# Set-up of a two-layer graph network: ScalarE scales half of adj, column order of the first square, spacing of R's powers, row sums for the bias

**Trace summary.** One profiled execution on the slowest core, in us unless ns is written; L12 is line 12 of the kernel. 1 busy time (PEld: TensorE's weight loads), 2 busy tenths in 40 slices (PEclk: granted clock), 3 DMA queues, 4 the chain that ended last, 5 costly groups with the idle time before them and its releaser, 6 DMA issues.

```text
span 409.4 us, 5526 instructions
## 1 busy us (share of the span) xinstructions
PE 394.5 (96%) x2025; PEld 332.3 (81%) x2025; DVE 281.2 (69%) x812; ACT 132.3 (32%) x333; POOL 92.6 (23%) x84
## 2 busy tenths in 40 slices
PE   7999999999999999999999999999999999999855
PEld 6688867989878988887889878978898798996445
DVE  6979574766875785479427865793278666895792
ACT  5442323232131335433213354232133432334310
POOL 2200002204401532023215350232253700311000
PEclk9999999999999999999999999999999999999986
DMA  7900000000002300000232032002320420000022
GB/s 237 334 2 0 2 2 0 2 0 2 1 27 79 100 2 1 0 2 0 79 90 90 0 104 104 0 2 77 101 80 1 104 103 2 0 2 1 0 104 102
DMA packets 15533, 19.83 MB, mean 48 GB/s; under 512 B 1809, under 2 KB 9361, under 8 KB 15506
## 3 DMA queue, kind: packets, MB, share of 16 engines
q1 hardware_dynamic: 13410, 14.16, 10.2%
q0 software_dynamic: 1664, 5.25, 4.6%
q10 hardware_dynamic: 432, 0.07, 0.1%
HBM read 11.08 MB, written 8.39 MB: 48 GB/s over the span
## 4 chain that ended last, share of the span: by engine, by line
PE 85%; DVE 7%; issue 4%; ACT 2%; DMA 1%; POOL 1%; POOLq 0%
PE bank L442 24%; PE bank L444 23%; PE bank L443 23%; PE bank L705 2%; PE bank L607 2%; PE bank L731 1%; PE bank L537 1%; DVE X L1217 1%; DMA lr<-in_alpha 1%; POOL X L365 1%; PE bank L663 1%; PE bank L467 1%; PE bank L665 1%; PE bank L717 1%; DVE Mf L1220 1%
## 5 line engine op out<-in xcount | busy, mean ns | idle before, releaser
L1217 DVE TENSOR_TENSOR X<-bank,X 128x128 f32<-128x128 f32 (+2 forms) x96 | 36.0, 375 | 53.5 <-ACT B2h L901 29.6
L442 PE MATMUL bank<-Zh,Vh 128*128 128x384 f32 x192 | 65.9, 343 | 0.5 <-DVE B2l L1217 0.5
L444 PE MATMUL bank<-Zh,Vl 128*128 128x384 f32 x192 | 64.7, 337 | 0.0
L443 PE MATMUL bank<-Zl,Vh 128*128 128x384 f32 x192 | 64.7, 337 | 0.0
L917 ACT ACTIVATE Vh<-bank 128x512 fp32r<-128x512 f32 x48 | 28.3, 598 | 87.7 <-PE bank L444 87.3
L442 PE MATMUL bank<-MT_hi,x0h 128*128 128x512 f32 x128 | 52.2, 408 | 0.0
L444 PE MATMUL bank<-MT_hi,x0l 128*128 128x512 f32 x128 | 50.8, 397 | 0.0
L443 PE MATMUL bank<-MT_lo,x0h 128*128 128x512 f32 x128 | 50.6, 396 | 0.0
L1217 DVE TENSOR_TENSOR Vl<-bank,Vh 128x512 fp32r<-128x512 f32 x32 | 22.1, 690 | 35.2 <-ACT Vh L917 35.2
L442 PEld LDWEIGHTS bank<-Zh,Vh 128*128 128x128 f32 x192 | 36.1, 188 | 3.8 <-DVE B2l L1217 2.5
L901 ACT ACTIVATE B<-bank 128x128 f32<-128x128 f32 x64 | 17.7, 276 | 65.2 <-PE bank L444 65.2
(11 more groups left out here) (273 smaller groups left out, 799.4 us busy)
## 6 DMA issues: line engine op xcount, KB each, us to landing
X<-in_x SPq DMA_DIRECT2D x4, 1024.0 KB, 8.0
x_rows<-X SPq DMA_DIRECT2D x12, 256.0 KB, 2.3
out<-X SPq DMA_DIRECT2D x3, 1024.0 KB, 4.4
A<-in_adj SPq DMA_DIRECT2D x4, 256.0 KB, 4.2
y_rows<-yf SPq DMA_DIRECT2D x2, 512.0 KB
out<-X SPq DMA_DIRECT2D x1, 512.0 KB, 2.8
out<-X SPq DMA_DIRECT2D x2, 256.0 KB, 2.2
rows<-x_rows,gidx POOLq DMA_INDIRECT x12, 3.6
```

What stands on the lines that cost most here:

```text
L442: pe.matmul(o, ah, bh, start=start, stop=False)
L443: pe.matmul(o, ah, bl, start=False, stop=False)
L444: return pe.matmul(o, al, bh, start=False, stop=stop)
L1217: return dve.tensor_tensor(o, x_, y_, op)
```

**Timings so far.**

| | us |
|---|---|
| median of 3 runs (lowest, highest) | 411.63 (410.56, 412.43) |
| the profiled execution, its own time | 411.25 |
| its span in the profile | 409.4 |
| PE busy | 394.5 (96%) |
| DVE busy | 281.2 (69%) |
| ACT busy | 132.3 (32%) |
| POOL busy | 92.6 (23%) |
| mean granted TensorE clock, share of full speed | 0.987 |

**Reference program.**

```python
def first_layer(x0, adj, alpha, w, d, fc_w, fc_b):   # x0 = relu(layernorm(x))
    h = einsum('bnd,ed->bne', x0, fc_w) + fc_b
    alph = sigmoid(alpha)[:, None]
    w_eff = w * clip(d, 0, 1) @ w.T
    dt = 1 / 8
    for _ in range(8):
        ax = einsum('nm,bmd->bnd', adj, h)
        h = h + dt * (alph * 0.5 * (ax - h) + h @ w_eff - h + x0)
    return h

x = x + first_layer(relu(layernorm(x)), adj, ...)
h = relu(layernorm(x))
x = x + attention(h, W_lin, W_val, a, W_out, adj, src, dst)
```

**Change tried.** Four parts, all in the set-up. (1) ScalarE scales adj's tiles 1 and 3 (`scaled`), VectorE tiles 0 and 2; VectorE still adds the diagonal to all four. All four tiles are transposed before the matmul of R, and ScalarE's copies come in another order. (2) The square's first two columns go tile by tile (t outer, c inner) instead of column by column. (3) R's powers 1 to 8 are spread differently: 1, 2 and 3 behind tiles 1, 2 and 3, then 4 and 5 as before, then 6, 7 and 8 inside the square's columns 2 and 3; the stack's columns are laid out as fc_w, fc_b, R, and powers 1 and 8 take only the first 129 of 257 columns (R itself is kept in slot 1's last 128 columns, which power 1 does not write). (4) The row for M squared comes from M's row sums, which VectorE takes (`setup_sums`, four reductions of 128x512) and splits into a high and a low part (`setup_ones`), so that `setup_bias_first` has 9 matmuls for 17; the row in question then arrives as two, and `setup_ccols` writes its coefficient twice.

```diff
--- before
+++ after
@@ -121,7 +121,7 @@
...
             onesr = sb("onesr", [P, N], F32R, middle_scope)
-            rowsel = sb("rowsel", [P, POW, 4], F32R, middle_scope)
+            rowsel = sb("rowsel", [P, 1 + NT, 4], F32R, middle_scope)
             urow = sb("urow", [Q * BLOCKS, N], F32, middle_scope)
...
@@ -144,7 +144,8 @@
...
 
-        wT, wTd, R = feat[:, 0, :], feat[:, 1, :], feat[:, 2, :]
+        wT, wTd = feat[:, 0, :], feat[:, 1, :]
+        R = stack[:, 1, D + 1:2 * D + 1]
         zt = vv[:, :, :].rearrange("p b e -> p (b e)")
...
@@ -161,6 +162,7 @@
...
         hm = tiny[:, 16:16 + 2 * HEADS]
+        sums1 = tiny[:, 28:28 + NT]
         logb = lr[:, 3 * P + 64:3 * P + 64 + ET * GH].rearrange("p (t b) -> p t b", t=ET)
...
@@ -176,7 +178,7 @@
...
 
-        names = """ld_alpha ld_w ld_stack ld_cols ld_idx ld_l1 ld_a vv_free sel_clear iota_done sig_done m_step m_done m_hi
+        names = """ld_alpha ld_w ld_stack ld_cols ld_idx ld_l1 ld_a vv_free sel_clear u1_step iota_done sig_done m_step m_part m_done m_hi
             m_lo mt_mm mt_hi mt_lo z_step r_mm r_sb st_mm st_sb zt_done zt_mm zk_hi zk_lo
...
@@ -280,7 +282,7 @@
...
             sp.dma_start(stack[:, 0, 0:D], fc_w).then_inc(S.ld_stack, 16)
-            sp.dma_start(stack[:, 0, 2 * D:2 * D + 1], fc_b.rearrange("(p o) -> p o", o=1)).then_inc(S.ld_stack, 16)
+            sp.dma_start(stack[:, 0, D:D + 1], fc_b.rearrange("(p o) -> p o", o=1)).then_inc(S.ld_stack, 16)
             sp.wait_ge(S.ld_alpha, 16)
...
@@ -451,11 +453,9 @@
...
                 pe.transpose(PZ[0][:, 0:P], wraw[:, 0, :], ident[:, :]).then_inc(S.r_mm, 1)
-                setup_transposes(2, 3)
+                setup_transposes(2, NT)
                 pe.wait_ge(S.r_sb, 3)
                 pe.matmul(PZ[0][:, P:2 * P], wTd, wT, start=True, stop=True).then_inc(S.r_mm, 1)
-                setup_transposes(3, NT)
-                setup_power(1)
 
...
@@ -464,7 +464,8 @@
...
                     pe.wait_ge(S.st_sb, i - 1)
-                pe.matmul(PZ[1][:, 0:2 * D + 1], R, stack[:, i - 1, :], start=True, stop=True).then_inc(S.st_mm, 1)
+                n = D + 1 if i in (1, STEPS) else 2 * D + 1
+                pe.matmul(PZ[1][:, 0:n], R, stack[:, i - 1, 0:n], start=True, stop=True).then_inc(S.st_mm, 1)
 
...
@@ -482,8 +483,8 @@
...
                     for t in range(NT):
-                        if j == 2 and t % 2 == 0 and (c == 2 or t == 0):
-                            setup_power(6 + t // 2 if c == 2 else 8)
+                        if j == 2 and (t == 2 or (c == 3 and t == 0)):
+                            setup_power(6 if c == 2 else 7 + t // 2)
                         if j == 3 and c == 0:
...
@@ -492,15 +493,14 @@
...
 
-                for c in range(2):
-                    for t in range(NT):
-                        if c == 0:
-                            pe.wait_ge(S.mt_hi, t + 1)
+                for t in range(NT):
+                    pe.wait_ge(S.mt_hi, t + 1)
+                    pe.wait_ge(S.m_lo, t + 1)
+                    for c in range(2):
                         pe.matmul(PL[c][:, :], Mh[:, t, c, :], M1h[:, t, :], start=(t == 0), stop=False)
-                        if c == 0:
-                            pe.wait_ge(S.m_lo, t + 1)
                         pe.matmul(PL[c][:, :], Ml[:, t, c, :], M1h[:, t, :], start=False, stop=False)
-                    setup_power(2 + c)
+                    if t:
+                        setup_power(t)
                 for c in range(2):
...
@@ -528,14 +528,10 @@
...
                 pe.wait_ge(S.tb_step, 4)
-                pe.wait_ge(S.mt_lo, 2 * NT)
-                n = 0
-                for j, parts in enumerate(([onesr[:, :]], [M1h, M1l], [M2h, M2l])):
-                    for m in parts:
-                        for t in range(NT if j else 1):
-                            rhs = m[:, t, :] if j else onesr[:, :]
-                            mm = pe.matmul(PL[0][0:4, :], rowsel[:, j, :], rhs, start=(n == 0), stop=(n == 4 * NT))
-                            n += 1
+                pe.matmul(PL[0][0:4, :], rowsel[:, 0, :], onesr[:, :], start=True, stop=False)
+                for m in (M1h, M1l):
+                    for t in range(NT):
+                        mm = pe.matmul(PL[0][0:4, :], rowsel[:, 1 + t, :], m[:, t, :], start=False, stop=(m is M1l and t == NT - 1))
                 mm.then_inc(S.tb_mm, 1)
...
@@ -1023,21 +1019,23 @@
...
                 act.activation(small[:, 16:16 + NT], small[:, 0:NT], ACT.Sigmoid).then_inc(S.sig_done, 1)
+                scaled(1)
                 high(0)
+                scaled(3)
                 high(1)
...
                 act.activation(wTd, PZ[0][:, 0:P], ACT.Copy, scale=small[:, 20:21]).then_inc(S.r_sb, 1)
+                turned(0)
+                turned(1)
                 high(2)
...
                 act.activation(R, PZ[0][:, P:2 * P], ACT.Copy, scale=DT).then_inc(S.r_sb, 1)
-                turned(0)
+                turned(2)
                 high(3)
-                turned(1)
+                turned(3)
                 stack_copy(1)
-                turned(2)
-                turned(3)
                 stack_copy(2)
...
@@ -1045,8 +1043,8 @@
...
                 stack_copy(6)
+                square_copy(2, 2)
                 stack_copy(7)
-                square_copy(2, 2)
                 x0_round(0, 0)
...
@@ -1056,6 +1054,11 @@
...
 
+            def scaled(t):
+                act.wait_ge(S.m_step, 1)
+                act.wait_ge(ld_adj[t], 16)
+                act.activation(Mf[:, t, :, :], A[:, t, :].rearrange("p (q c) -> p c q", c=NT), ACT.Copy, scale=scol_col[:, t:t + 1]).then_inc(S.m_part, 1)
+
             def high(t):
...
@@ -1066,7 +1069,8 @@
...
                 act.wait_ge(S.st_mm, i)
-                copy(stack[:, i, :], PZ[1][:, 0:2 * D + 1]).then_inc(S.st_sb, 1)
+                n = D + 1 if i in (1, STEPS) else 2 * D + 1
+                copy(stack[:, i, 0:n], PZ[1][:, 0:n]).then_inc(S.st_sb, 1)
 
...
@@ -1493,19 +1497,21 @@
...
                 ts(ident[:, :], idgrid, 0.0, None, ALU.is_equal).then_inc(S.id_done, 1)
-                ts(stack[:, 0, D:2 * D], idgrid, 0.0, None, ALU.is_equal).then_inc(S.r_sb, 1)
+                ts(stack[:, 0, D + 1:2 * D + 1], idgrid, 0.0, None, ALU.is_equal).then_inc(S.r_sb, 1)
 
...
 
-                for t in range(NT):
-                    if t == 0:
-                        dve.wait_ge(S.m_step, 1)
-                    dve.wait_ge(ld_adj[t], 16)
-                    ts(Mf[:, t, :, :], A[:, t, :].rearrange("p (q c) -> p c q", c=NT), scol_col[:, t:t + 1], None, ALU.mult).then_inc(S.m_step, 1)
-                    dve.wait_ge(S.m_step, 2 + t)
+                dve.wait_ge(S.m_step, 1)
+                for t in range(NT):
+                    if t % 2 == 0:
+                        dve.wait_ge(ld_adj[t], 16)
+                        ts(Mf[:, t, :, :], A[:, t, :].rearrange("p (q c) -> p c q", c=NT), scol_col[:, t:t + 1], None, ALU.mult).then_inc(S.m_step, 1)
+                        dve.wait_ge(S.m_step, 2 + t // 2)
+                    else:
+                        dve.wait_ge(S.m_part, 1 + t // 2)
                     stt(Mf[:, t, t, :], ident[:, :], ccol[:, t:t + 1], Mf[:, t, t, :], ALU.mult, ALU.add).then_inc(S.m_done, 1)
...
@@ -1553,7 +1559,7 @@
...
                     for k in range(STEPS - i):
-                        last = stt(ztk(k), stack[:, i, D:2 * D], DT * comb(i + k, k), ztk(k), ALU.mult, ALU.add)
+                        last = stt(ztk(k), stack[:, i, D + 1:2 * D + 1], DT * comb(i + k, k), ztk(k), ALU.mult, ALU.add)
                 last.then_inc(S.z_step if i < STEPS - 1 else S.zt_done, 1)
...
@@ -1562,8 +1568,8 @@
...
                     n = Q * (k // POW) + k % POW
-                    for c in (n, n + 4) if k >= POW else (n,):
-                        mm = ts(ccols[:, c:c + 1], stack[:, STEPS - k, 2 * D:2 * D + 1], float(comb(STEPS, k)), None, ALU.mult)
+                    for c in sorted({n + 4 * low_ + twin for low_ in range(2 if k >= POW else 1) for twin in range(2 if k % POW == 2 else 1)}):
+                        mm = ts(ccols[:, c:c + 1], stack[:, STEPS - k, D:D + 1], float(comb(STEPS, k)), None, ALU.mult)
                 mm.then_inc(S.tb_step, 1)
...
@@ -1573,15 +1579,23 @@
...
                 dve.wait_ge(S.tb_step, 2)
+                dve.wait_ge(S.u1_step, 1)
                 dve.memset(onesr[:, :].bitcast(F32), 1.0)
...
                 dve.memset(rowsel[:, :, :].bitcast(F32), 0.0).then_inc(S.tb_step, 1)
-                for j in range(POW):
-                    if j == 0:
-                        dve.wait_ge(S.tb_step, 3)
-                    mm = dve.memset(rowsel[:, j, j:j + 1].bitcast(F32), 1.0 if j else 1.0 / P)
-                mm.then_inc(S.tb_step, 1)
+                dve.wait_ge(S.tb_step, 3)
+                dve.memset(rowsel[:, 0, 0:1].bitcast(F32), 1.0 / P)
+                dve.memset(rowsel[:, 1:1 + NT, 1].bitcast(F32), 1.0)
```

(10 more changed lines are left out.)

**After the run.** New time over old: 0.9908, so faster.

| | before | changed |
|---|---|---|
| first comparison: median us (lowest, highest) | 411.41 (410.56, 412.43) | 407.66 (407.61, 407.72) |
| its ratio, 95% interval | | 0.9908 [0.9885, 0.9931] |
| second comparison: median us (lowest, highest) | 411.54 (409.99, 412.43) | 408.75 (407.50, 409.69) |
| its ratio, 95% interval | | 0.9932 [0.9916, 0.9949] |
| span of the profiled execution, first comparison | 409.4 | 405.9 |

The changed kernel is faster, by 3.75 us in the first comparison and by 2.79 us in the second. First the chain of waits of the changed kernel in the set-up (start us, us, what). It answers to the earlier trace rows.

What follows compares the result with a forecast made beforehand. TensorE was taken to bound the kernel, with the chain of waits on it from about 10 us on. The terms -1.0 - 0.5 - 0.2 - 1.86 + 0.2 + 0.3 = -3.1 us gave 408.5 us, range 406.7 to 410.5.

Steps and rivals of the forecast that it cites:

- The bias rows: In the set-up's bias matmuls on TensorE: eight fewer of 17, at 0.232 us each, take 1.86 us off the chain.
- Making the selection rows: On VectorE between the cube's last column and the first blocks: two more dependent small operations cost about 0.2 us.
- The four row sums on VectorE: Ahead of the cube's second low part: four reductions make 2.6 us against 2.12 us idle; later gaps absorb the rest.
- Scaling two tiles on ScalarE: Ahead of the last transposes: M ready, and the square started, about 1.0 us earlier with two of four scalings on ScalarE.
- Powers of R and the square's order: In the set-up on TensorE: power 6 further back fills a 0.5 us wait; halved powers count 0.2 us.
- the halved powers: Powers 1 and 8 save about 0.2 us each of 0.43; the first stood in idle time, so 0.2 counts.
- VectorE late for x0: VectorE's statistics of x begin up to 1 us later while TensorE comes earlier for x0: 0.3 us of new waiting.

**Why the prediction was right in its sum and wrong in three of its terms.**

The main cause of the gain: eight of 17 bias matmuls left TensorE, the engine that sets the end. The bias rows took 2.09 us for 3.94, and with 0.28 us more of waiting ahead of them the part is worth 1.57 us in the traces. With the 17 matmuls put back alone the kernel took 410.02 us, 0.9981 of the kernel before, for 0.9932 with nine; with nine matmuls of no use added ahead of the bias rows of the changed kernel it took 410.62 us, 0.9989. The second part is idle time of TensorE closed inside the square of M (the scaled adj), 1.68 us, of which 0.66 us was given back; that part is read from the traces. The forecast was 408.5 us; the first comparison measured 407.66 and the second 408.75.

- **The bias rows, forecast -1.86 us: held.** They measured -1.85 us, at 0.232 us a matmul on both sides.
- **Making the selection rows, forecast +0.2 us: held, a little small.** VectorE makes these rows, which pick what each bias matmul adds up, just ahead of a low part (B2l) that TensorE needs. TensorE's wait for B2l grew from 0.3 to 0.6 us, and the stretch from the first blocks to the bias rows from 6.85 to 7.13 us.
- **The four row sums on VectorE, forecast to fit into idle time: held.** They took 2.46 us in a gap of 2.12 us, and the low part of the cube behind them began at 44.93 us for 44.92. The stretch from TensorE's transposes of the Z blocks (built from powers of R) to its first matmul of the blocks is 3.79 us with and without them.
- **Scaling two tiles on ScalarE, forecast -1.0 us: this step failed.** It priced ScalarE's scaling like VectorE's, about 0.6 us. It took 1.21 us, while a copy of the same 128x512 on ScalarE without the rearrangement of its input took 0.63 us, and VectorE took 0.69 us for the scaling with it. Not all of the difference need be the rearrangement, as the scaling also takes its factor from a column, which made a 128x128 copy 0.10 us longer (0.38 for 0.28); no run separates the two at 128x512. The Trainium skill, page "SBUF — State Buffer", section "Door 1: The DMA port swizzle (why `[64,N]` ≈ `[32,N]`)", says that SBUF, the on-chip memory, has lines of 16 bytes and that each access that goes to a new line has a price; the scaling reads every fourth fp32, so each element lies in a line of its own. ScalarE's 1.21 us for 0.63 agrees with that, VectorE's 0.69 us shows no such price. With the 17 bias matmuls put back, adj's tile 1 was ready at 5.21 us and the square began at 9.55 us; with VectorE also scaling all four tiles, and never waiting for adj, it began at 9.99: a gain of 0.44 us. VectorE had two scalings of 0.62 us less to do there, but waited 0.59 and 0.22 us for ScalarE's: 1.24 - 0.81 = 0.43 us. And neither engine can start before adj is there. Even at 5.21 us ScalarE had been waiting for it. Where adj's arrival is what both wait for, ScalarE's way was the longer one: 4.33 us from the scaling of tile 1 to the square (6.24 to 10.57) for 4.20 (7.25 to 11.45). In the first trace of the changed kernel tile 1 was scaled from 6.24 us on, and the square began 0.52 us later than before.
- **Powers of R and the square's order, forecast -0.7 us: right sign, too small.** The square went from 15.99 to 14.31 us. Its TensorE work did not shrink: 48 matmuls at 0.234 us and seven powers at 0.43 us make 14.24 us, and after it is six powers at 0.43 and two at 0.22, the same sum, since the half-wide power 1 moved in from idle time ahead of the square. So the 0.2 us forecast for the halved powers did not come, and the gain is idle time alone: 1.75 us was idle before and 0.05 after. The prediction counted the wait for a power's copy at the 0.5 us that the profile's list of waits names; by the starts of the matmuls it cost 0.8 us. It left out the gaps at the square's first column, another 1.0 us, where TensorE had only two matmuls for each transposed tile that arrived (one gap of 0.3 us is named in the list). Going tile by tile gives it four. With the new order and spacing alone, and neither ScalarE's scalings nor the row sums, the square also took 14.31 us; the order and the spacing were not run apart.
- **VectorE late for x0, the layer's normalized input, forecast +0.3 us: this step failed in its reason and in its size.** It came, 0.66 us, as two gaps of TensorE ahead of products with x0 (0.25 and 0.34 us). The prediction blamed ScalarE's two scalings and a later rounding of M's last tile. With VectorE scaling all tiles the stretch from the square's end to the transposes of the Z blocks stayed at 21.53 us, for 20.86 before. What did it is ScalarE's new order of copies, whatever engine scales: M's roundings of tiles 2 and 3 stood behind the transposed tiles, and VectorE waited 0.9 and 0.5 us for them ahead of the statistics of x. With the two roundings moved ahead the stretch was 20.86 us again and the kernel took 407.06 us beside 408.75.

The forecast terms gave -3.1 us. The set-up measured 0.52 - 1.68 + 0.66 + 0.28 - 1.85 = -2.07 us in the first pair of traces, and would be -3.1 us with the square begun at 9.55 us, as where adj came earliest. That the sum agrees is luck, as four errors cancel there: the gain ahead of the square was set too high by 0.5 and the one inside it too low by 1.0, the loss by VectorE's lateness too low by 0.4 and that by the selection rows by 0.1 us.

The other 1.4 us between the first two traces can't be counted as the change's. They lie in the last 14 us, whose instructions are the same in both. There TensorE's granted clock is at 0.50 (1.2 GHz) for 10.2 us before and 6.8 us after. A second trace of the changed kernel had 10.2 us too, and a span of 407.9 for 405.9 us; 1.3 us of that lie in the last stage, and 0.8 us ahead of it at full clock, 0.53 us of them a wait of TensorE for VectorE at 303 us. With nine matmuls added the work behind the bias rows began where it did before, and the low stretches still took 6.8 us, so the later start alone does not bring the longer ones. In eight traces of seven programs the clock came back between two low stretches where it had fallen at most 0.6 us after the first of the last stage's scatter matmuls, and stayed low to the end where it had fallen 0.8 to 1.4 us after it; what makes it fall earlier or later against the work was not settled. The Trainium skill, page "TensorE: Matmul & The Clock Gate", section "What's actually happening", says that the window in which TensorE's activity is judged is free-running and doesn't begin anew with a kernel. The two traces of one program agree with that, as the clock fell 0.5 us before that matmul in one and 0.8 us after it in the other.

Executions with a like mean clock give another comparison: at 0.991 or 0.992 the kernel before took 409.83 to 410.69 us (seven executions) and the changed one 407.50 to 408.54 us (four, from both comparisons), 2.4 us apart in their medians, close to the set-up's 2.07 us. The times alone do not resolve the smaller parts: with only the new order and spacing left the ratio to the kernel before was 0.9992 [0.9974, 1.0011], though the set-up was 1.06 us shorter in the trace.

**What to carry to other kernels.**

Price an operation moved to another engine by that engine's row with the same access pattern, not by its rows with contiguous data, and look whether the load that feeds it leaves anything to gain. Where TensorE waits for tiles one by one, subtract its matmuls' time from the stretch: the difference is the idle time, and the two named waits held less than half of it here (0.8 of 1.75 us). When copies on a feeding engine are put in another order, follow who waits for each that moved back, and compare a change of one or two microseconds by stretches of the trace as well as by medians.

**What the runs showed of the hardware.**

- ScalarE took 1.21 us for a 128x512 fp32 scaling that reads every fourth element, for 0.63 us of a contiguous copy; VectorE took 0.69 us for that scaling.
- adj's tile 1, whose load is issued between 0.7 and 2.2 us in all kernels, ended its reader's wait at 5.21, 5.84, 6.12, 6.16, 6.24 and 7.25 us in six traces; in two others VectorE read it at about 5.8 us without waiting. With ScalarE as the reader the square began 4.32 to 4.34 us later in four traces, and 4.59 us later in the one (5.84 us) where tile 3's scaling began late as well; with VectorE as the reader it was 4.20 us.
- Two traces of one program held 6.8 and 10.2 us at half clock in the last stage, which took 13.4 and 14.7 us; their spans differed by 2.0 us.
